# Rotary products and sums of a retention layer in two halves, and router weights turned one unit later in a mixture layer

**Profiler page.** How to read it: one execution, slowest core, us unless ns; L and a number is a source line. 1 busy time by engine, 2 the same in 40 slices (tenths; PEclk the granted TensorE clock), 3 DMA queues, 4 the chain that set the end, 5 groups by cost and what they waited for, 6 DMA issues and landing times.

```text
span 1261.8 us, 15655 instructions
## 1 busy us (share of the span) xinstructions
PE 1093.3 (87%) x5959; PEld 619.0 (49%) x5959; DVE 730.5 (58%) x1413; ACT 423.5 (34%) x629; POOL 300.2 (24%) x193
## 2 busy tenths in 40 slices
PE   2699745579999968998989799998699999999997
PEld 0234334457777733443433477776444444444443
DVE  1899566553444456565657588887344444444442
ACT  1010111123333333444444223332144444444443
POOL 1000087605444421000001244444211111111100
PEclk9799978889999978999999899999599999999998
DMA  8864030000000000000000000000000002000201
GB/s 180 194 151 87 13 66 1 0 3 1 1 1 1 1 25 1 1 1 1 1 1 1 13 26 26 26 26 1 1 1 1 1 2 50 1 1 1 51 1 35
DMA packets 34281, 31.38 MB, mean 25 GB/s; under 512 B 28896, under 2 KB 30560, under 8 KB 32416
## 3 DMA queue, kind: packets, MB, share of 16 engines
q1 hardware_dynamic: 33712, 29.74, 10.6%
q10 hardware_dynamic: 432, 0.59, 0.1%
q0 software_dynamic: 64, 0.07, 0.0%
HBM read 25.53 MB, written 4.82 MB: 24 GB/s over the span
## 4 chain that ended last, share of the span: by engine, by line
PE 65%; DVE 19%; POOL 8%; issue 3%; ACT 3%; DMA 1%; ACTq 0%; SPq 0%; DVEq 0%; POOLq 0%
PE ps L563 11%; PE ps L572 10%; PE ps L297 8%; PE ps L1453 7%; PE ps L503 3%; PE ps L484 3%; PE ps L555 3%; PE ps L308 3%; PE ps L442 3%; DVE hc L914 3%; PE ps L283 2%; POOL zs L1253 2%; POOL ln_rs L384 2%; POOL rot L1290 2%; PE ps L433 2%
## 5 line engine op out<-in xcount | busy, mean ns | idle before, releaser
L384 POOL TENSOR_TENSOR ln_rs<-ln_ve,nhalf 128x12 f32<-128x12 f32 x44 | 100.0, 2273 | 555.7 <-DVE ln_ve L347 342.8
L1185 ACT ACTIVATE hc<-ps 128x768 f32<-128x768 f32 x176 | 133.3, 808 | 168.1 <-PE ps L563 168.1
L958 DVE SCALAR_TENSOR_TENSOR zc<-ztm,ps 128x384 f32<-128x384 f32 x176 | 89.6, 550 | 153.3 <-PE ps L555 153.3
L563 PE MATMUL ps<-zc,gw1x 64*128 64x384 f32 x704 | 139.8, 516 | 0.0
L572 PE MATMUL ps<-hc,gw 128*64 128x384 f32 x704 | 132.8, 499 | 0.0
L914 DVE TENSOR_TENSOR hc<-hact,ps 128x768 f32<-128x768 f32 x88 | 83.9, 953 | 80.9 <-PE ps L494 65.5
L1152 ACT ACTIVATE hact<-ps,fb 128x768 f32<-128x768 f32 x88 | 79.2, 900 | 93.6 <-PE ps L484 93.5
L1453 PE MATMUL ps<-ring,ident 128*128 128x512 f32 x224 | 99.1, 603 | 5.5 <-DVE ring L1549 2.5
L792 DVE TENSOR_TENSOR zs<-sig,ps 128x768 f32<-128x768 f32 x44 | 42.0, 954 | 97.2 <-PE ps L297 97.2
L563 PEld LDWEIGHTS ps<-zc,gw1x 64*128 64x128 f32 x704 | 61.5, 189 | 46.0 <-issue 22.9
L484 PE MATMUL ps<-ztm,fw 64*128 64x384 f32 x352 | 78.3, 523 | 0.0
(11 more groups left out here) (206 smaller groups left out, 1832.7 us busy)
## 6 DMA issues: line engine op xcount, KB each, us to landing
rows<-in_x_rows_dram SPq DMA_DIRECT2D x24, 528.0 KB, 11.7
tabc<-in_tables_dram SPq DMA_DIRECT2D x11, 384.0 KB, 3.0
out_dram<-hid SPq DMA_DIRECT2D x8, 384.0 KB, 4.9
xch<-in_x_dram SPq DMA_DIRECT2D x2, 1024.0 KB, 10.5
lnbuf<-in_x_dram SPq DMA_DIRECT2D x2, 1024.0 KB, 21.8
wdyn<-dynamic_weights SPq DMA_DIRECT2D x8, 144.0 KB, 3.1
out_dram<-hid SPq DMA_DIRECT2D x4, 256.0 KB, 3.7
gw<-in_L_ffn_W_dram SPq DMA_DIRECT2D x3, 256.0 KB, 4.5
```

Of the source, the lines that this page charges most:

```text
L384: p.tensor_tensor(ln_rs[:, par], ln_ve[:, par], nhalf[:, :], ALU.pow).then_inc(S(ph + "rs_ready"), 1)
L563: mm = pe.matmul(ps[:, 2 * (u % 2) + h, 0:TW], gw1x[half[h], P * e:P * e + P], zc[half[h], u % 4, :], start=True, stop=True)
L958: v.scalar_tensor_tensor(zc[:, u % 4, :], ztm[:, par, u // 8, :], 1.0, ps[:, 4 + u % 2, 0:TW], ALU.add, ALU.mult).then_inc(S("xzc_ready"), 1)
L1185: s.activation(hc[:, u % 4], ps[:, b:b + 2, 0:TW], ACT.Relu).then_inc(S("xh_act"), 1)
```

**Timings so far.**

| | before |
|---|---|
| median of 3 runs | 1259.95 us |
| profiled execution | 1263.84 us |
| span of its trace | 1261.8 us |
| TensorE busy | 1093.3 us, 87% |
| VectorE busy | 730.5 us, 58% |
| ScalarE busy | 423.5 us, 34% |
| GpSimd busy | 300.2 us, 24% |
| mean granted TensorE clock | 0.943 |

**Computes.**

```python
h = tok_embed(x); h = concat([h, txt_embed(x_txt)])
h = h + L0_attn(layernorm(h))
h = h + L0_ffn(layernorm(h))      # mixture 1: 8 experts, top 2, gelu, hidden 64
h = h + L1_attn(layernorm(h))     # retention
h = h + L1_ffn(layernorm(h))      # mixture 2: 8 experts, top 2, relu, hidden 128

def L0_ffn(tokens):
    probs = softmax(tokens @ router_w.T); rw, re = top_k(probs, 2)
    combine = zeros(N, 8).at[arange(N)[:, None], re].set(rw / rw.sum(-1))
    return tokens + sum(combine[:, e:e+1] * (gelu(tokens @ w1[e] + b1[e]) @ w2[e] + b2[e]) for e in range(8))

def L1_attn(x):
    Q = xpos_rope(x @ W_Q); K = xpos_rope(x @ W_K, downscale=True); V = x @ W_V
    # xpos_rope: r1 = (x1 cos - x2 sin) scale, r2 = (x1 sin + x2 cos) scale
    return (einsum('bnd,bmd->bnm', Q, K) * D) @ V     # D[n, m] = 0.96875 ** (n - m) for n >= m
```

**Modification.** In mixture 1 the transposes of the next group's combine weights move, in the last unit, from ahead of `outputs` and `spread` to behind them. In retention each of the two products (512 elements a partition) becomes two of 256, first both of q and then both of k; GpSimd's sum becomes one for q and one for k, each with a semaphore of its own; TensorE transposes the two pairs of q once the sum of q is there, then the two of k.

```diff
                     if u == 1 and ahead is not None:
                         pe.wait_ge(S("mzt_ready"), 2 * ahead + 1)
                         turn(pe, "m", ahead, 1 - par, 1)
+                    if u >= LAG:
+                        outputs(g, par, u - LAG)
+                    elif late(g, 1):
+                        outputs(g - 1, 1 - par, U + u - LAG)
+                    spread(g, par, u)
                     if u == 7 and ahead is not None:
                         if late(g, 1):
                             pe.wait_ge(S("mh_added"), 2 * g)
                         else:
                             pe.wait_ge(S("mlg_used"), ahead + 1)
                         turn_comb(pe, "m", ahead)
-                    if u >= LAG:
-                        outputs(g, par, u - LAG)
-                    elif late(g, 1):
-                        outputs(g - 1, 1 - par, U + u - LAG)
-                    spread(g, par, u)
...
             def turn_qk(g, t):
                 k = TG * g + t
-                pe.wait_ge(S("rot_ready"), k + 1)
+                pe.wait_ge(S("rotq_ready"), k + 1)
                 if late(g, 1) or t >= 1:
                     pe.wait_ge(S("qkT_ready"), k)
-                for pair in range(2):
-                    for n in range(2):
+                for n in range(2):
+                    if n:
+                        pe.wait_ge(S("rot_ready"), k + 1)
+                    for pair in range(2):
                         mm = pe.transpose(ps[:, 7, ...], rot[:, t, n, 2 * pair:2 * pair + 2, :]..., ident[:, :])
...
-                v.tensor_tensor(rA[:, :, :, :].rearrange("p n b d -> p b n d"), q4(0), tb(0), ALU.mult)
-                v.tensor_tensor(rB[:, :, :, :].rearrange("p n b d -> p b n d"), q4(2 * D), tb(1), ALU.mult).then_inc(S("rope_read"), 1)
+                for n in range(2):
+                    v.tensor_tensor(rA[:, n, :, :], q4(0)[:, :, n, :], tb(0)[:, :, n, :], ALU.mult)
+                    v.tensor_tensor(rB[:, n, :, :], q4(2 * D)[:, :, n, :], tb(1)[:, :, n, :], ALU.mult).then_inc(S("rope_read" if n else "rope_q"), 1)
...
             def rope(g, t):
+                p.wait_ge(S("rope_q"), TG * g + t + 1)
+                p.tensor_tensor(rot[:, t, 0], rA[:, 0], rB[:, 0], ALU.add).then_inc(S("rotq_ready"), 1)
                 p.wait_ge(S("rope_read"), TG * g + t + 1)
-                p.tensor_tensor(rot[:, t, :, :, :], rA[:, :, :, :], rB[:, :, :, :], ALU.add).then_inc(S("rot_ready"), 1)
+                p.tensor_tensor(rot[:, t, 1], rA[:, 1], rB[:, 1], ALU.add).then_inc(S("rot_ready"), 1)
```

**Estimate beforehand.** TensorE's order was taken to pace mixture 1, and the loop over GpSimd's sum to bound part of retention's tiles, VectorE leading the rest. 1260 - 12 (mixture 1) - 4 (retention) = 1244 us, between 1237 and 1253.

**After the run.** Run time went down by 1.2%.

The changed kernel takes 1246.5 us, the median of 4 runs (1244.18 to 1247.17). Its ratio to the kernel before is 0.9884, with a 95% interval of 0.9856 to 0.9912: 15 us faster by this ratio, between 11 and 18 (the two medians, 1259.95 and 1246.5 us, lie 13.5 apart). One of the four runs of before behind this ratio was disturbed (1296.45 us) and is left out.

A forecast was written before the change was run, and what follows sets the result against it.

The forecast's parts named there:

- 12 us of gain: Mixture 1: bias product, outputs and spread fill TensorE's wait for the next weights; 1.2 us a group, 12 us over 10.
- some waits: Mixture 1: some of TensorE's waits for the weights are shorter, so 1.2 us a group is taken rather than 1.34.
- 4 us forecast: Retention: 9 us gained from the shorter loop and 5 us paid by VectorE, 4 us net.
- The step that failed: Retention: half sum runs under the products of k, two transposes move ahead; a loop-bound tile saves about 0.7 us.
- The price: Retention: VectorE's products of 256 in place of 512 cost some 0.15 us more for each tile, 5 us paid.
- The rival that did not come: VectorE limits nearly all retention tiles, paying 9 us; mixture 1's gain becomes a later wait; about 1266 us, slower 0.03.

**Why the prediction was right, and where it was not.**

**The main cause: 1.15 us a group in mixture 1, shown.** The forecast was 1244 us and 12 us of gain from turning the next weights behind the last unit's outputs and spread. The time is 1246.5 us. With this part of the change alone, retention as before, the kernel takes 1248.4 us, ratio 0.9899, and mixture 1 is 11.5 us shorter than in a kernel with the old order and a like clock (222.3 against 233.8 us). The reasoning was that TensorE stands idle in front of transposes of weights that VectorE still works on, 1.8 us a group, while bias product, outputs and spread (1.34 us) behind them need none of these weights. That held. A group's period fell from 21.33 to 20.19 us, and TensorE's wait from 18.0 us to 0.5. With only bias product and outputs moved ahead of the transposes, and the spread still behind them, the period fell by 0.97 us, exactly what the two took before, and 6.4 us of the wait stayed. So it is TensorE's own work that fills the wait, and not an earlier last product on VectorE. The parts as the traces show them, 11.5 us here and 1.1 in retention, add up to 12.6, within the interval of 11 to 18 us for the whole.

**Why 1.15 and not 1.34.** The forecast took 1.2 us a group instead of 1.34 because "some waits" would be shorter. None was: the wait before was 3.61 us in the first group and 1.60 in each of the other nine, always longer than the work moved into it. That 1.2 comes so near to 1.15 is luck in this respect. What limits the gain is TensorE's own order, which grew: the bias product, which took 0.17 us behind the transposes, now takes 0.37 behind the hidden values, the next group's hidden values take 0.85 behind the transposes where they took 0.65 behind the spread, and 0.07 us are left idle in front of the transposes. 1.60 - 0.20 - 0.20 - 0.07 is 1.13, and 1.14 was measured. The last unit of a group in the changed kernel, with no other engine in the chain (start us, us, what; 484 hidden values, 463 bias product, 503 outputs, 494 spread, 449 transposes of the weights):

```profile
580.59 0.65 PE ps L484 x4
581.24 0.37 PE ps L463
581.61 0.80 PE ps L503 x4
582.40 0.38 PE ps L494 x2
582.78 0.07 issue
582.84 0.52 PE ps L449 x3
583.36 0.85 PE ps L484 x4
584.21 0.80 PE ps L503 x4
```

In the kernel before, the chain left TensorE in the last units of a group: from 584.91 to 592.45 us it went from ScalarE's gelu through VectorE's products and small operations up to `combS`.

**Retention: 4 us forecast, about 1 us in the traces.** The stretch between the mixtures fell by 1.1 us with the full change and by 0.4 with the retention part alone. Timed alone, the retention part has a ratio of 0.9979 (0.9965 to 0.9994), 2.6 us; what of this goes beyond the stage lies in unchanged code, at least in part under a higher granted clock, and whether it is the change's doing stays open. The step that failed is the forecast that a tile bound by the loop of projection, products, sum and transposes saves about 0.7 us, 9 us over the stage. The wait for GpSimd's sum did nearly vanish (15.0 to 1.9 us), so the mechanism is there. But in a steady group the sum led in one tile of three only (VectorE waited 1.25 us for the projection there and 0.03 in the other two), and there a second chain stood right behind. From the end of the last product of that tile, the kernel before went (start us, us, what):

```profile
777.69 0.07 issue
777.76 1.92 POOL rot L1290
779.68 0.04 issue
779.73 0.66 PE ps L668 x4
780.38 1.30 PE ps L658 x8
781.68 0.02 issue
781.71 0.69 DVE rA L1006
```

4.02 us to the next product, over the rotary sum. The changed kernel (its first line is still the last product, which ends at 777.57):

```profile
777.24 0.33 DVE rB L1010
777.57 1.12 DVE lnbuf L354
778.69 0.04 issue
778.73 0.56 PE ps L643 x3
779.29 0.02 issue
779.32 0.50 ACT zt L1117
779.82 0.04 issue
779.86 1.37 PE ps L658 x8
781.23 0.02 issue
781.25 0.42 DVE rA L1009
```

3.68 us, over the layer norm of the next group, its transposes and its copy, which the projection waits for. The saving is 0.34 us a group, not 0.7 a tile. The norm's product (line 354) is itself 0.24 us longer there than before, because of the early half sum beside it, as the last section tells; by these rows the saving would be about 0.6 us without that, an estimate that no run tests.

**The price was sized right and falls in every tile.** Four products of 256 take 1.42 us from the first start to the last end where two of 512 took 1.30: 0.12 us a tile, 0.36 us a group of three, 4 us in 33 tiles. Gain and price cancel: the rotary products of one tile come 15.63 us apart from group to group after and 15.58 before. With the products halved and all else in retention left as it was, the stage grew by 4.3 us (166.4 to 170.7). The prediction said 5 us paid. What the halves still gain comes from the two ends, where no norm of a next group stands beside the loop. At the start, from the first product to the first transposes, it is 1.61 us after (693.20 to 694.81) and 2.69 before (708.41 to 711.10), 1.1 us once. In the last group, from its first product to the transposes of its last tile, it is 11.58 us after (848.57 to 860.15) and 12.72 before (864.46 to 877.18), again 1.1 us; its first tile, bound by the loop, took 4.19 us where it took 4.67. Between these two ends the changed kernel is 0.4 us longer (153.8 against 153.4). The kernel with the retention part alone and the one with the mixture part alone show the same 11.58 and 12.72 us. The Trainium skill, page "VectorE: DVE Perf Modes", section "The TRN2 errata — SBUF-src ops pay a fixed extra latency per instruction", says of operations that read SBUF that the latency is paid between instructions, once by one large tile and each time by many small ones. These products read one operand from SBUF and one from PSUM; the 0.12 us for two more instructions agrees in kind.

**A busy VectorE was not the whole reason.** After the result I held that the halves gave little only because VectorE is busy. With two state operations a tile taken off VectorE, retention was 160.6 us with whole products and 160.8 with halves. The relief of 5.8 us shows VectorE on the path. With halves the chain then goes over the norm of the next group, and the halves lengthen that chain by 0.51 us a group (its product takes 1.47 us where it took 0.96). What they would save without this loss is not shown.

**The rival that did not come.** The strongest way to a slower kernel was put at 1266 us: VectorE, the limit in nearly every tile, pays 0.27 us in each of 33, 9 us, and mixture 1 gains nothing. These terms add up to 1269, not 1266. The price was 0.12 us a tile, and mixture 1 kept its gain.

**What to carry to other kernels.**

A wait in the middle of an in-order engine's program is filled by any later work that does not need what is waited for; the gain is the smaller of two numbers, the work moved (here 1.34 us, and 0.97 where only the outputs moved) and the wait less what the engine's own order grows by with its new neighbours (here 1.60 - 0.47). Before splitting an operation to shorten a loop, follow the second chain into the same consumer: the wait that vanishes (here 15.0 us) says little, and the gain is the distance to the next chain (here 0.34 us a group). The extra instructions are paid in every tile, the saved latency only where that loop leads.

**What the runs showed of the hardware.**

GpSimd's sum and VectorE's last norm product, both with two operands in SBUF, hardly run side by side. In the changed kernel with VectorE relieved, the two engines (start us, us, line) stood so:

```profile
776.10 1.47 DVE L354 TENSOR_TENSOR lnbuf<-lnbuf,ln_rs 128x768 f32<-128x768 f32 x1
777.50 0.68 DVE L1015 TENSOR_TENSOR pmat<-ps,causal 128x512 f32<-128x512 f32 x1
```

```profile
776.03 0.73 POOL L1288 TENSOR_TENSOR rot<-rA,rB 128x256 f32<-128x256 f32 x1
776.72 1.45 POOL L1290 TENSOR_TENSOR rot<-rA,rB 128x256 f32<-128x256 f32 x1
```

The product, 0.95 us by itself, starts 0.07 us behind the first half sum and takes 1.47; the second half sum, 0.73 us by itself, ends 0.6 us after the product. By themselves the three add up to 2.41 us; here they take 2.14 from the first start to the last end. In the kernel before, the product came first and took 0.95 us while the whole sum took 1.92 instead of 1.27. The mask, which reads PSUM, runs beside the sum at no cost (in the kernel before a mask of 0.68 us started at 772.62 us and a sum of 1.28 at 772.78). So a short sum ahead of the product makes VectorE pay, where a sum behind it makes GpSimd pay. The Trainium skill, page "SBUF — State Buffer", section "SBUF: two separate sides", says the pair of ports that VectorE and GpSimd share is an exclusive lock, held for a whole instruction by whoever starts first, a VectorE operation with two SBUF inputs against a GpSimd operation that reads SBUF among them. These rows agree to within 0.14 us an operation: a product of 0.95 us behind the rest of the half sum (0.66 us) would take 1.61, and it took 1.47. In the full change the product took 0.24 us longer in each of 9 norms (1.19 against 0.95); with the products halved but the sum whole it took 0.95, so the early half sum is what lengthens it.
